# Output projection in float16 halves, with the normalised attention output split on three engines, and another start-up order

## What was changed

- The output projection becomes float16: `wo` is scaled by a power of two and split into `wo_hi` and `wo_lo`, the normalised y into `y_hi` (ScalarE, `high_y`) and `y_lo` (GpSimd for the first of four parts, VectorE for three, `low_y`). It takes three float16 matmuls where there was one in float32.
- The normalisation of y's parts 0 and 1 moves to the end of the iteration before, ahead of the low part of x; parts 2 and 3 come first in the iteration. The inverse row sums are made earlier in VectorE's order.
- The largest weights are taken in two pairs (q and k, then v and o), and go across partitions over a TensorE transpose, with a small matmul to spread the result, in place of GpSimd's reduction. The weights of k are split after the low part of x, and those of v and o an iteration later than those of q.
- Wo gets its own semaphore, and the expert weights are loaded two iterations later than before.
- The stacks of q and k take two transfers each, and not four. The order of the dimensions in `qk_parts`, `parts_dram` and `z_dram` changes to fit. The row sums are fetched in two transfers.
- v is no longer scaled back; the scale of v and of wo together is applied in the residual addition (`out_scale`).

```diff
+        wo_hi = sb("wo_hi", [P, PAIRS, D], F16)
+        wo_lo = sb("wo_lo", [P, PAIRS, D], F16)
...
-        qk_parts = sb("qk_parts_sb", [P, 2, QT, 2, L], F16)
+        qk_parts = sb("qk_parts_sb", [P, 2, 2, QT, L], F16)
...
-        n_stack = 16 * 4
+        n_stack = 16 * 2
...
-            sp.dma_start(wo_sb[:, :, :], wo.rearrange("(c p) d -> p c d", p=P)).then_inc(rest_loaded, 16)
...
+            sp.dma_start(wo_sb[:, :, :], wo.rearrange("(c p) d -> p c d", p=P)).then_inc(w_loaded["o"], 16)
+            def load_rest():
+                sp.dma_start(wr_sb[:, :], wr).then_inc(rest_loaded, 16)
+                sp.dma_start(br_sb[:, :], br.unsqueeze(0)).then_inc(rest_loaded, 16)
+                with nc.allow_non_contiguous_dma(reason="a kilobyte of biases, once"):
+                    sp.dma_start(b1_sb[:, :], b1.rearrange("e f -> f e")).then_inc(rest_loaded, 16)
+                sp.dma_start(w1_sb[:, :, :], w1.rearrange("e d f -> d e f")).then_inc(rest_loaded, 16)
+                sp.dma_start(w2_sb[:, :, :], w2.rearrange("e f d -> f e d")).then_inc(rest_loaded, 16)
+                sp.dma_start(b2_half[:, :, :], b2.unsqueeze(0).broadcast_to([P, E, D])).then_inc(rest_loaded, 16)
...
-                reach_apart(sp, split_done[c], b + 2, w_loaded)
-                reach_apart(sp, stacked[c], times(n_stack, b, 1), w_loaded)
-                sp.dma_start(parts_dram[n].rearrange("odd part d g n -> (d g) odd part n"),
...
+                sp.dma_start(parts_dram[n].rearrange("part odd d g n -> (d g) part odd n"),
                              qk_parts[:, n]).then_inc(parts_out[c], 16)
...
             def stack(b, n, c, nxt):
...
-                for odd in range(2):
-                    for a in range(2):
-                        rows = slice(odd * STACK + a * 2 * DK, odd * STACK + (a + 1) * 2 * DK)
-                        if c == "q":
-                            src = parts_dram[n, odd].rearrange("part d g n -> d part (g n)")
-                            dst = q_stack[nxt][rows]
-                        else:
-                            part = parts_dram[n, odd, a].rearrange("d g n -> d (g n)")
-                            src = part.unsqueeze(1).broadcast_to([DK, 2, PAIRS * L])
-                            dst = k_stack[nxt][rows]
-                        sp.dma_start(dst.rearrange("p g n -> p (g n)"), src).then_inc(stacked[c], 16)
+                reach_apart(sp, parts_out[c], times(16, b, 2), w_loaded["q"])
+                for m in range(2):
+                    if c == "q":
+                        src = parts_dram[n].rearrange("part odd d g n -> (odd d) part (g n)")
+                        dst = q_stack[nxt][m::2]
+                    else:
+                        src = parts_dram[n, m].rearrange("odd d g n -> (odd d) (g n)").unsqueeze(1)
+                        src = src.broadcast_to([2 * DK, 2, PAIRS * L])
+                        dst = k_stack[nxt][m::2]
+                    sp.dma_start(dst.rearrange("p g n -> p (g n)"), src).then_inc(stacked[c], 16)
...
+                    reach_apart(sp, rowsum_copied, b + 0, w_loaded["q"])
+                    for i in range(2):
+                        sp.dma_start(sums[i * DV:(i + 1) * DV, :],
+                                     rowsum[0::COPIES, i * L:(i + 1) * L].rearrange("g (c n) -> g c n", n=T * H)
+                                     ).then_inc(sums_loaded, 16)
...
+                    sp.dma_start(z_dram.rearrange("i g (c n) -> (i g c) n", n=T * H), z[:, :]).then_inc(z_out, 16)
...
-                                     z_dram[:, i, :].unsqueeze(0).broadcast_to([DV, PAIRS, L])).then_inc(z_widened, 16)
+                                     z_dram[i].unsqueeze(0).broadcast_to([DV, PAIRS, L])).then_inc(z_widened, 16)
...
+                if isinstance(b, int) and b == 0:
+                    load_rest()
...
+                if OUT in it.parts:
+                    reach_apart(pool, y_hi_done[0], b - 1, consts_done)
+                    reach_apart(pool, unit_done["wo"], b - 2, consts_done)
+                    pool.tensor_tensor(y_lo[:, 0:2, :], y_sb[par][:, 0:2, :], y_hi[:, 0:2, :], ALU.subtract
+                                       ).then_inc(y_split[0], 1)
...
-                if b == -2:
-                    pool.wait_ge(absmax_done, 1)
-                    pool.partition_all_reduce(w_max[:, :], w_absmax[:, :], P, bass.bass_isa.ReduceOp.max
-                                              ).then_inc(wmax_done, 1)
...
+                def high_y(g):
+                    reach(act, y_normed[g], b - 1)
+                    reach(act, unit_done["wo"], b - 2)
+                    nc.scalar.activation(y_hi[:, 2 * g:2 * g + 2, :], y_sb[par][:, 2 * g:2 * g + 2, :], ACT.Copy
+                                         ).then_inc(y_hi_done[g], 1)
...
-                    nc.scalar.activation(qk_parts[:, n, :, 0, :], ps(c).rearrange("p (t n) -> p t n", t=QT),
+                    nc.scalar.activation(qk_parts[:, n, 0, :, :], ps(c).rearrange("p (t n) -> p t n", t=QT),
                                          ACT.Copy).then_inc(hi_done[c], 1)
...
+                if isinstance(b, int) and b == 0:
+                    act.wait_ge(scales_done[0], 1)
+                if isinstance(b, int) and b == 2:
+                    act.wait_ge(rest_loaded, 16 * 6)
...
+                if OUT in it.parts:
+                    high_y(0)
+                    high_y(1)
                 if it.attends:
                     square(0)
+                if OUT in it.parts:
+                    high_y(2)
+                if it.attends:
                     square(1)
                 if SUM in it.parts:
                     copy_y(2, 0, nxt)
                 if HEAD in it.parts:
                     high_part("q", 0)
+                if OUT in it.parts:
+                    high_y(3)
                 if SUM in it.parts:
                     reach(act, unit_done["rowsum"], b + 0)
-                    reach(act, sums_loaded, times(16, b, -1))
+                    reach(act, sums_loaded, times(32, b, -1))
                     nc.scalar.activation(rowsum[:, :], ps("rowsum")[:, :], ACT.Copy).then_inc(rowsum_copied, 1)
                 if HEAD in it.parts:
                     high_part("k", 1)
...
-            def scale_weights():
-                dve.wait_ge(w_loaded, 48)
-                for i, c in enumerate("qkv"):
+            def maxima(g):
+                for i, c in enumerate(WEIGHT_PAIRS[g]):
+                    dve.wait_ge(w_loaded[c], 16)
+                    src = wo_sb[:, :, :].rearrange("p c d -> p (c d)") if c == "o" else wqkv[:, slice(*w_cols[c])]
+                    last = dve.tensor_reduce(w_absmax[:, g, i:i + 1], src, AX_X, ALU.max, apply_absolute_value=True)
+                last.then_inc(absmax_done, 1)
+            def scale_weights(g):
+                dve.wait_ge(top_across, g + 1)
+                dve.tensor_reduce(w_top[:, g:g + 1], ps_s[0][0:2, g, 0:P], AX_X, ALU.max).then_inc(top_step, 1)
+                dve.wait_ge(top_step, 4 * g + 1)
+                dve.tensor_scalar(w_floor[:, g:g + 1], w_top[:, g:g + 1], TINY, None, ALU.max).then_inc(top_step, 1)
+                dve.wait_ge(top_step, 4 * g + 2)
+                dve.tensor_scalar(w_top2[:, g:g + 1].bitcast(U32), w_floor[:, g:g + 1].bitcast(U32), 0x7F800000, None,
+                                  ALU.bitwise_and).then_inc(top_step, 1)
+                dve.wait_ge(top_step, 4 * g + 3)
+                dve.tensor_scalar(w_diag[:, g, :], ident[0:2, 0:2], w_top2[:, g:g + 1], None, ALU.mult
+                                  ).then_inc(top_step, 1)
+            def finish_scales(g):
+                dve.wait_ge(pow2_wide, g + 1)
+                dve.tensor_copy(w_pow2[:, g, :], ps_s[1][:, g, 0:2]).then_inc(scale_step, 1)
+                dve.wait_ge(scale_step, 3 * g + 1)
+                dve.reciprocal(w_inv[:, g, :], w_pow2[:, g, :]).then_inc(scale_step, 1)
+                if g == 0:
+                    dve.tensor_tensor(qk_pow2[:, :], w_pow2[:, 0, 0:1], w_pow2[:, 0, 1:2], ALU.mult).then_inc(scale_step, 1)
+                    dve.wait_ge(scale_step, 3)
+                    dve.tensor_scalar(t_scale[:, :], qk_pow2[:, :], SPLIT_GAIN ** -2 * float(DK) ** -0.5, None,
+                                      ALU.mult).then_inc(scales_done[0], 1)
+                else:
+                    dve.wait_ge(scale_step, 5)
+                    dve.tensor_tensor(out_pow2[:, :], w_pow2[:, 1, 0:1], w_pow2[:, 1, 1:2], ALU.mult).then_inc(scale_step, 1)
+                    dve.wait_ge(scale_step, 6)
+                    dve.tensor_scalar(out_scale[:, :], out_pow2[:, :], SPLIT_GAIN ** -2, None, ALU.mult
+                                      ).then_inc(scales_done[1], 1)
+                dve.tensor_scalar(w_gain[:, g, :], w_inv[:, g, :], SPLIT_GAIN, None, ALU.mult).then_inc(gains_done, 1)
+            def split_weights(c):
+                g = 0 if c in "qk" else 1
+                i = WEIGHT_PAIRS[g].index(c)
```

(124 more changed lines are left out.)

62 lines of the change are left out of this document (16 added, 46 removed).

## The computation

```python
def taylor_exp(x):                      # feature map of width 1 + d + d*d, d = 16
    x2 = (x[..., :, None] * x[..., None, :]).reshape(*x.shape[:-1], d * d) / r2
    return jnp.concatenate([ones, x / rrd, x2 / rd], axis=-1)

def attention(h, Wq, Wk, Wv, Wo):       # b=32, l=256, 16 heads, value width 64
    q, k, v = (h @ W).reshape(b, l, 16, -1).transpose(0, 2, 1, 3)   # for Wq, Wk, Wv
    A = jnp.tril(jnp.einsum('bhnf,bhmf->bhnm', taylor_exp(q), taylor_exp(k)))
    y = jnp.einsum('bhnm,bhme->bhne', A, v)
    z = 1.0 / (row sums of A + 1e-12)
    return (y * z[..., None]).transpose(0, 2, 1, 3).reshape(b, l, 1024) @ Wo

def experts(x, Wr, br, W1, b1, W2, b2):
    _, idx = jax.lax.top_k(x[:, 0, :] @ Wr + br, 2)
    h = gelu(jnp.einsum('bsd,bkde->bkse', x, W1[idx]) + b1[idx])
    return (jnp.einsum('bkse,bkef->bksf', h, W2[idx]) + b2[idx]).sum(1) / 2

x = x + attention(layernorm(x), Wq, Wk, Wv, Wo)
x = x + experts(layernorm(x), ...)
```

## Where the time went without the edit

| what | value |
|---|---|
| time, median of 3 runs | 705.09 us |
| profiled execution: its own time, span | 704.51 us, 702.7 us |
| mean granted TensorE clock | 0.981 |
| 200 to 300 us: busy PE, DVE, ACT, POOL (of 100 us) | 99.83, 79.91, 71.10, 54.73 us |
| 300 to 400 us: L443, once per batch, occurs | 5 times (20.0 us per batch) |
| 0 to 20 us, 20 to 40 us: PE busy | 2.73 us, 12.82 us |
| first q projection (L837) starts, after waiting 11.38 us | 17.93 us |
| first v projection (L847) starts, after waiting 3.48 us | 24.14 us |
| GpSimd's maximum over partitions (L454) ends; VectorE idle before L574 | 13.79 us; 5.56 us |
| high part of q or k (L493), low part (L631), adding keys (L625): mean of one | 597, 686, 679 ns |
| z_wide from DRAM (L368): from issue to landing | 6.8 us |

### Profiler output for the unedited kernel

How to read it: one execution, slowest core, us unless ns; L and a number is a source line. 1 busy time by engine, 2 the same in 40 slices (tenths; PEclk the granted TensorE clock), 3 DMA queues, 4 the chain that set the end, 5 groups by cost and what they waited for, 6 DMA issues and landing times. The chain is left out here.

```text
span 702.7 us, 18206 instructions
## 1 busy us (share of the span) xinstructions
PE 652.1 (93%) x5952; PEld 433.8 (62%) x5952; DVE 523.4 (74%) x1268; ACT 461.0 (66%) x739; POOL 358.9 (51%) x651
## 2 busy tenths in 40 slices
PE   0588999999999999999999999999999999999854
PEld 0244667666666676666666766666667666666553
DVE  3467878788787787787877878878778778777721
ACT  0568677666776776667767766677677666786410
POOL 1144655565545555555455555554655555655621
PEclk9999999999999999999999999999999999999986
DMA  6336666566666665566566656666666556665330
GB/s 180 102 109 168 167 159 163 137 151 148 160 147 158 159 158 146 140 150 159 145 158 159 158 143 147 142 163 144 158 158 157 147 143 147 161 138 138 77 76 15
DMA packets 119852, 100.78 MB, mean 143 GB/s; under 512 B 17938, under 2 KB 111378, under 8 KB 119826
## 3 DMA queue, kind: packets, MB, share of 16 engines
q1 hardware_dynamic: 119826, 100.44, 58.5%
HBM read 78.39 MB, written 21.50 MB: 142 GB/s over the span
## 5 line engine op out<-in xcount | busy, mean ns | idle before, releaser
L415 POOL TENSOR_SCALAR_AFFINE_SELECT a_sb<-a_sb 128x512 f32<-128x512 f32 x256 | 187.1, 731 | 187.4 <-DVE a_sb L619 187.4
L478 ACT ACTIVATE a_sb<-ps_s,t_scale 128x768 f32<-128x768 f32 x256 | 223.9, 908 | 82.3 <-PE ps_s L784 81.2
L619 DVE TENSOR_SCALAR a_sb<-a_sb 128x768 f32<-128x768 f32 x256 | 163.2, 638 | 55.7 <-ACT a_sb L478 55.1
L801 PE MATMUL ps_y<-a_sb,v_sb 128*64 128x256 f32 (+1 forms) x2048 | 195.3, 333 | 0.0
L801 PEld LDWEIGHTS ps_y<-a_sb,v_sb 128*64 128x64 f32 x2048 | 127.2, 137 | 57.4 <-issue 20.6
L857 PE MATMUL ps_m<-wo_sb,y_sb 128*128 128x128 f32 x1024 | 123.7, 279 | 0.4 <-DVE y_sb L656 0.4
L857 PEld LDWEIGHTS ps_m<-wo_sb,y_sb 128*128 128x128 f32 x1024 | 117.7, 193 | 6.2 <-issue 5.3
L486 ACT ACTIVATE y_sb<-ps_y 128x512 f32<-128x512 f32 x128 | 77.8, 608 | 35.6 <-PE ps_y L801 35.6
L656 DVE TENSOR_TENSOR y_sb<-z_wide,y_sb 128x512 f32<-128x512 f32 x128 | 95.9, 789 | 3.5 <-DMA z_wide<-inverse_sums 3.5
L625 DVE TENSOR_TENSOR a_sb<-a_sb 128x512 f32<-128x512 f32 x128 | 86.9, 679 | 0.5 <-POOL a_sb L415 0.5
L498 ACT ACTIVATE v_sb<-ps_m,v_scale 128x512 f32<-128x512 f32 x128 | 83.3, 711 | 5.3 <-PE ps_m L847 5.2
(11 more groups left out here) (67 smaller groups left out, 790.2 us busy)
## 6 DMA issues: line engine op xcount, KB each, us to landing
z_wide<-inverse_sums SPq DMA_DIRECT2D x64, 512.0 KB, 6.8
qk_parts<-qk_parts_sb SPq DMA_DIRECT2D x64, 256.0 KB, 2.3
q_stack<-qk_parts SPq DMA_DIRECT2D x128, 128.0 KB, 2.7
k_stack<-qk_parts SPq DMA_DIRECT2D x128, 128.0 KB, 2.7
x_in<-in_L_attn_hidden_states SPq DMA_DIRECT2D x32, 128.0 KB, 7.0
x_res<-in_L_attn_hidden_states SPq DMA_DIRECT2D x32, 128.0 KB, 6.7
out<-y_out SPq DMA_DIRECT2D x32, 128.0 KB, 3.4
w_sb<-in_L_ffn_W SPq DMA_DIRECT2D x2, 512.0 KB
```

What stands on the lines that cost most here:

```text
L415: pool.affine_select(out=blocks, in_=blocks, compare_op=ALU.is_ge, fill=0.0, base=0, pattern=[[0, 2], [0, 2], [1, P]], channel_multiplier= ...
L478: nc.scalar.activation(a_sb[par][:, p, :, P:P + HC], ps_s[p % 2][:, :, 0:HC], ACT.Square, bias=1.0, scale=t_scale[:, 0:1]).then_inc(square ...
L619: dve.tensor_scalar(part, part, 1.0, None, ALU.add).then_inc(one_added[p], 1)
L801: last = pe.matmul(ps_y[i * DV:(i + 1) * DV, p % 2, 0:cols[1] - cols[0]], v_sb[side][:, t, h * DV:(h + 1) * DV], a_sb[side][:, p, i, cols[ ...
```

## A guess before measuring

TensorE, 99.9% busy with a 20.00 us period, sets the pace; 705 us plus 36 us over 29 batches, less 7 us at start and end, gives 734 us. Predicted 733 us, range 680 to 748 us.

## Timing with the edit

Change in run time: +11.8%.

The changed kernel takes 787.25 us (median of 4 runs, 786.14 to 792.04) against 705.0 us: a ratio of 1.118, 95% interval 1.113 to 1.123. The forecast was 733 us. The profiled execution has a span of 790.3 us against 702.7 us.

A forecast was written before the change was run, and what follows sets the result against it.

The forecast's parts named there:

- two detours on VectorE and ScalarE: Added work before q and before "up" makes TensorE wait about 1.0 us and 1.2 to 1.6 us, together 2.2 to 2.6 us.
- The projection saves 0.9 us per batch.: Output projection on TensorE: 48 float16 matmuls take an estimated 2.9 us instead of 3.84 us, about 0.9 us less per batch.
- Two normalisations ahead of x's low part make q wait about 1.0 us.: VectorE makes two normalisations, 1.6 us, before x's low part; with 0.6 us of slack TensorE waits about 1.0 us.
- The longer chain from x's low part to 'up': "Up" starts 3.28 us after q; splitting q's bank now follows 4.9 us of work, so TensorE waits 1.2 to 1.6 us.
- The step that failed: The two normalisations on VectorE ahead of x's low part were counted as 1.6 us of work.
- The sums themselves: 2.2 to 2.6 us added against 0.9 us saved: period 21.2 to 21.6 us; 705 + 36 - 7 = 734 us.
- The start gains about 4 us.: At the start a transpose replaces GpSimd's cross-partition maximum and the value weights wait their turn: about 4 us net gained.
- The last batches gain about 3 us.: The shorter output projection makes the last batches about 3 us faster.
- The other way it could go: VectorE catches up in its waits, 680 us.: Both detours fit in the slack, TensorE keeps most of 0.9 us per batch: about 680 us; chance of faster 0.25.

## Review

### Why the prediction was wrong

**The main cause of the 82 us is a ring that the new order of VectorE closes through DRAM.** The prediction said: projection 0.9 us shorter per batch, two detours on VectorE and ScalarE of 2.2 to 2.6 us together, period 21.2 to 21.6 us, 733 us. The period became 22.72 us. Before the change, z_wide was needed only in the next iteration, an estimated 3.5 us after it had landed (from the rows below), and the round trip cost next to nothing (3.5 us of waiting in 3 places of the whole run). The change puts the first two normalisations ahead of x's low part in the same iteration. So x's low part waits for z_wide, z_wide for the row sums, the row sums for q in TensorE's order, and q for x's low part. In the round from 333.49 us that ring takes 22.5 us: 4.0 us from the end of x's low part to the copy of the row sums, 5.4 us to the store of the inverse sums, 2.6 us to the issue of z_wide, 7.8 us to the normalisation, 2.6 us to the end of the next low part. With z_wide filled from a fixed array, all work and all bytes kept, the kernel took 727.6 us instead of 787.25 us, and VectorE's wait for z_wide fell from 64.3 us to 0.4 us. And VectorE's new order alone, put into the kernel before with its float32 projection, its four stack transfers and no splitting, took 825.8 us with 70.1 us of waiting for z_wide.

Point by point:

- **"The projection saves 0.9 us per batch."** Right. With the float16 projection alone in the old order the period fell from 20.08 to 19.11 us and the time from 705.0 to 679.5 us, TensorE 99.8% busy at the full clock. In the changed kernel the matmuls start 55.8 ns apart (19 steps from 341.42 to 342.48 us). The Trainium skill, "TensorE: Matmul & The Clock Gate", section "Wait — 56ns, not 53.3ns?", states 55.6 ns for 128 columns; the trace agrees.
- **"Two normalisations ahead of x's low part make q wait about 1.0 us."** Right in kind and nearly in size, for the work alone: with neither round trip nor splitting the period was 19.93 us, 0.82 us above the short projection in the old order, and q waited 0.73 us per time. This step, and the other differences of the changed kernel with it, the new start among them, took back 20.0 us (679.5 to 699.5 us, one run each).
- **"The longer chain from x's low part to 'up' (the experts' first product, which takes over q's bank) costs 1.2 to 1.6 us."** Right in kind, somewhat too large. Adding the splitting of y to that kernel raised the period by 0.97 us to 20.90 us and the time by 28.1 us to 727.6 us; TensorE waited 22.4 us in 28 places for q's bank, 0.8 us each.
- **The step that failed: the two normalisations were priced by their duration, 1.6 us, and not by the transfer they wait for.** The round trip on top took 59.7 us, 1.8 us in the period with the splitting present. Without the splitting it cost 32.1 us (699.5 to 731.6 us, 3.0 us of it a later start), since the ring is shorter there: the inverse sums are stored 7.19 us after x's low part and not 9.47 us. The prediction's terms gave 733 us for what is measured as 727.6 us without the ring, and the missing term of 59.7 us is more than the miss of 54 us. That the other terms came so near together is in part luck: with z_wide from the fixed array the period was 20.90 us, below the forecast 21.2 to 21.6 us, and the last batches were slower where a gain was forecast. The rows of the kernel before allowed the missing term to be seen (start us, length us):

```profile
336.82 1.29 SPq L368 DMA_DIRECT2D z_wide<-inverse_sums  x2
...
341.00 0.99 DVE L619 TENSOR_SCALAR a_sb<-a_sb 128x768 f32<-128x768 f32 x1
...
347.09 1.72 DVE L656 TENSOR_TENSOR y_sb<-z_wide,y_sb 128x512 f32<-128x512 f32 x2
```

  z_wide was issued at 336.82 us and takes 6.8 us to land, thus an estimated 343.6 us. It was used from 347.09 us on. The operation after which the change puts the normalisation ended at 341.99 us, before it landed.
- **The sums themselves** hold but for two trifles: 20.00 us and 2.2 to 2.6 us less 0.9 us are 21.3 to 21.7 us, and the terms add up to 734 us where 733 us was forecast.
- **"The start gains about 4 us."** The first low part of x comes 8.3 us earlier (9.07 against 17.38 us), but at the fifth batch the changed kernel is already 1.6 us behind (83.53 against 81.95 us); its first two waits for z_wide, 4.0 us up to 58.48 us and 2.9 us up to 81.79 us, fall in between. With z_wide from the fixed array the fifth low part came at 77.59 us, 4.4 us ahead. So the size was right and the ring ate it.
- **"The last batches gain about 3 us."** Wrong: from the last low part of x to the end of the span it takes 93.0 us against 79.0 us. Two waits for z_wide of 2.1 and 3.9 us lie in it and the clock is lower (0.66 against 0.78 in the last 45 us); with z_wide from the fixed array it is 86.0 us. What makes up the rest was not isolated.
- **"The other way it could go: VectorE catches up in its waits, 680 us."** That time exists, 679.5 us, but only with no splitting and the old order.

The differences between the runs add up: 705.0 - 25.5 (projection) + 20.0 (two normalisations ahead, and the rest of the change) + 28.1 (splitting) + 59.7 (round trip) = 787.3 us.

One limit: moving the two normalisations behind x's low part removed the wait for z_wide (5.7 us left) but saved only 15 us (772.4 us). In that order the chain from x's low part to "up" binds, at 21.57 us per round at the full clock, and TensorE, waiting 2.3 us in one place of each round, lost its full clock in 14 of 23 rounds. So with the ring gone in this way, another chain sets a pace only 1.15 us better.

The lower clock (0.933 against 0.981 in the mean) is not what makes the 22.72 us. Two neighbouring rounds of the changed kernel, from one low part of x to the next (us, then busy us of PE, PEld, DVE, ACT, POOL, clock, DMA share, GB/s):

```profile
333.49:355.99 22.50, 19.35 (x202) 12.44 (x202) 18.49 (x43) 15.89 (x28) 14.08 (x21) 1.00 0.50 135
355.99:378.11 22.12, 20.57 (x202) 12.80 (x202) 18.14 (x43) 16.11 (x28) 14.07 (x21) 0.92 0.53 138
```

From the 7th to the 30th batch, 11 of the 23 rounds had a granted clock of 0.99 or 1.00 and lasted 22.9 us in the mean; the 12 at 0.87 to 0.93 lasted 22.6 us. With no long wait, in the kernel with z_wide from the fixed array, the clock is 1.00 in every stretch of 100 us from 100 to 600 us. So in the changed kernel the low clock comes with the waits of the ring, and nothing shows that it makes the rounds longer.

### What to carry to other kernels

When an operation moves earlier in an engine's fixed order, price what it waits for, not only how long it lasts: follow its input back until the path meets the operation it now stands ahead of. If the path closes, its whole length, transfers and their issue queue included, is a lower bound of the period, however idle the engines are. A transfer that costs nothing in the profile may have its slack only from the iteration boundary that the move removes.

### What the hardware showed beyond that

- **A wait of TensorE can be paid twice.** In the kernel with the two normalisations behind x's low part, TensorE waited 2.3 us in one place of each round. The granted clock fell to the lower of its two levels, 1.2 GHz, for part of the round in 14 of 23 rounds, and a round of 21.57 us became one of 23.1 us. With waits of 0.7 and 0.8 us in a round, in the kernel with z_wide from the fixed array, and with none, in the kernel with only the shorter projection, the clock stayed at 1.00. In the changed kernel the clock fell in 12 of 23 rounds too, but these were no longer than the others (22.6 against 22.9 us): a low clock costs time only where what it slows lies on the chain that binds.
- **GpSimd and VectorE hold each other up.** In the kernel without the splitting, GpSimd filled two 128x2048 float16 arrays (1.80 us each) near the start. Two small scalings of VectorE lasted 3.61 us together, until just behind the end of the fills. With the fills moved to a later batch, the same two took 0.60 us.

```profile
4.93 1.80 POOL L451 MEMSET y_hi<- 128x2048 f16 x1
...
5.02 3.61 DVE L695 TENSOR_SCALAR xn<-x_in,mv,rstd 128x128 f32<-128x128 f32 x2 [0.53 <-POOL rstd L427]
6.67 1.80 POOL L452 MEMSET y_lo<- 128x2048 f16 x1
```

  In the other direction, GpSimd's copies of the chosen w1 take 1136 ns in the mean in the changed kernel against 318 ns before. One of them, beside two normalisations and a low part of y on VectorE (up to 336.75 us), took 2.01 us; the next, with none of these beside it, took 0.29 us:

```profile
334.41 1.27 DVE L715 TENSOR_TENSOR y_sb<-z_wide,y_sb 128x512 f32<-128x512 f32 x2
334.90 2.01 POOL L447 COPY w_sel<-w_sb 128x128 f32 x1 [4.11 <-issue]
```

  The Trainium skill, "GPSIMD Engine Reference", section "Specifications", states that GpSimd's SBUF interfaces are shared with VectorE and that VectorE's operations with two SBUF inputs, or in a two-port mode, contend with it. The copy beside the normalisations, which have two SBUF inputs, agrees. The scalings read one large tensor, and no row shows their mode.
